# Moving a Q projection group behind the Wo projection, and fillers a few steps forward, in a fused attention and FFN layer

### What does this kernel compute?

```python
# x: (16, 2048, 1024) f32; 16 heads of 64
q = einsum('bsm,hmd->bhsd', x, kernel[0]); k, v likewise with kernel[1], kernel[2]
attn = softmax(einsum('bhsd,bhtd->bhst', q, k) * scale)
out = einsum('bsf,fm->bsm', heads(einsum('bhst,bhtd->bhsd', attn, v)), WO)
x = layernorm(x + out)
x_prev = x shifted by one position, zero first
xr = mu_r * x + (1 - mu_r) * x_prev
xk = mu_k * x + (1 - mu_k) * x_prev
ffn = sigmoid(xr @ W_r.T) * (square(relu(xk @ W_k.T)) @ W_v.T)
x = layernorm(x + ffn)
```

### What does the change do?

Two edits. First, the first Q group of a tile (t > 0) is emitted after the Wo projection of the tile before and its casts, on TensorE's queue and on VectorE's, where it was emitted ahead of them. The two helpers for Wo and for its casts become one; they were always called one after the other. Second, for t > 0, the 17 fillers of the FFN are due 6 steps earlier and the last 5 (second layer norm) 4 steps earlier.

```diff
                 emit_wo_pairs(prev)
-                emit_wo_casts(prev)
                 last_ycast[0] = prev["yadds"]
...
                 u["aba_free"] = wo_last
                 u["yadds"] = nv
-
-            def emit_wo_casts(u):
                 wait("v", c_vg, c_vg.n)
                 ycast = 0
                 for op in range(0, 8, 2):
...
+                if prev is not None and t > 0:
+                    emit_wo_pairs(prev)
                 u["nxb"] = kv_nxb0[0] if t == 0 else xra_nxb[0]
                 use4[0] = True
                 q_group(t, 0, qev, u)
-                if prev is not None and t > 0:
-                    emit_wo_pairs(prev)
-                    emit_wo_casts(prev)
                 for oc in range(1, 8):
                     fillers.append((2 * oc - 1, mk_q(oc)))
...
-                        steps = [50 + 3 * i for i in range(17)]
-                        steps += [100 + 2 * i for i in range(5)]
+                        steps = [44 + 3 * i for i in range(17)]
+                        steps += [96 + 2 * i for i in range(5)]
...
         emit_wo_pairs(prev)
-        emit_wo_casts(prev)
         last_ycast[0] = prev["yadds"]
```

### What did one profiled run look like?

The page is one execution under the profiler, slowest core; times in us unless marked ns, Lnnn a source line. Parts: engine busy times, 40 slices in busy tenths (PEclk is TensorE's granted clock), DMA queues, the critical chain, the costliest instruction groups (busy, mean ns, idle before and its releaser), DMA issues.

```text
span 2726.0 us, 30096 instructions; the slowest of 8 cores (2710.8 to 2726.0 us)
## 1 busy us (share of the span) xinstructions
PE 2107.0 (77%) x10176; PEld 711.9 (26%) x10176; DVE 834.7 (31%) x1369; ACT 1244.9 (46%) x1441; POOL 20.1 (1%) x27
## 2 busy tenths in 40 slices
PE   0027898888988898889667989888889888979835
PEld 0003322222322232223223323232223232323212
DVE  0002300150435043404362204134244323423355
ACT  0000078557455745664400364837564746474511
POOL 0000000000000000000000000000000000000000
PEclk9998998889988899899878989888998898889867
DMA  9972300000330032001302102200130013001201
GB/s 174 203 194 31 67 27 1 10 23 1 89 113 1 2 103 98 1 29 65 108 16 31 62 31 78 63 32 1 63 109 31 1 63 108 32 1 63 93 31 62
DMA packets 85135, 157.23 MB, mean 58 GB/s; under 512 B 1984, under 2 KB 16384, under 8 KB 84992
## 3 DMA queue, kind: packets, MB, share of 16 engines
q1 hardware_dynamic: 61968, 123.84, 14.0%
q0 software_dynamic: 23024, 31.47, 7.7%
HBM read 155.31 MB, written 31.46 MB: 69 GB/s over the span
## 4 chain that ended last, share of the span: by engine, by line
PE 54%; ACT 19%; DVE 11%; DMA 9%; issue 7%; ACTq 1%; DVEq 0%; POOL 0%; SPq 0%; POOLq 0%
PE psg L99 27%; ACT pb L109 12%; PE pspv L99 11%; PE psden L99 10%; ACT lta L109 5%; DMA ws<-wts 4%; PE psa L99 3%; PE psb L99 3%; DMA wsc<-ws 3%; DVE xka L118 2%; DMA aba<-xT 2%; DVE stv L118 2%; DVE rg L118 1%; DVE xra L118 1%; DVE recb L118 1%
## 5 line engine op out<-in xcount | busy, mean ns | idle before, releaser
L109 ACT ACTIVATE pb<-psb 128x1024 bf16<-128x1024 f32 x512 | 524.3, 1024 | 400.1 <-PE psden L99 203.4
L109 ACT ACTIVATE pb<-psa 128x1024 bf16<-128x1024 f32 x512 | 523.3, 1022 | 353.1 <-PE psa L99 352.0
L99 PE MATMUL pspv<-pb,vtb 128*64 128x512 bf16 x2048 | 430.8, 429 | 24.5 <-DVE aba L118 24.4
L99 PE MATMUL psden<-pb,cstb 128*32 128x512 bf16 x2048 | 413.8, 413 | 0.0
L99 PE MATMUL psg<-xra,ws 128*128 128x512 bf16 x1320 | 350.1, 418 | 26.9 <-DVE qtb L118 20.9
L99 PE MATMUL psg<-aba,ws 128*128 128x512 bf16 x632 | 160.3, 409 | 236.1 <-DMA ws<-wsc 189.3
L99 PE MATMUL psa<-qtb,ktb 64*128 64x512 bf16 x1024 | 214.5, 403 | 85.1 <-ACT pb L109 82.8
L118 DVE TENSOR_TENSOR aba<-pspv,rsb 128x512 bf16<-128x512 f32 x64 | 44.3, 692 | 761.5 <-ACT rsb L109 760.5
L99 PE MATMUL psb<-qtb,ktb 64*128 64x512 bf16 x1024 | 207.0, 398 | 63.6 <-ACT pb L109 63.6
L99 PEld LDWEIGHTS pspv<-pb,vtb 128*64 128x64 bf16 x2048 | 111.0, 109 | 289.8 <-issue 289.7
L99 PEld LDWEIGHTS psg<-xra,ws 128*128 128x128 bf16 x1320 | 127.4, 104 | 223.0 <-issue 116.7
(11 more groups left out here) (100 smaller groups left out, 1594.9 us busy)
## 6 DMA issues: line engine op xcount, KB each, us to landing
ws<-wsc SPq DMA_DIRECT2D x36, 2048.0 KB, 9.6
ws<-wts POOLq DMA_DIRECT2D x8, 2048.0 KB, 25.2
y<-xT SPq DMA_DIRECT2D x8, 2048.0 KB, 10.8
outT<-outb SPq DMA_DIRECT2D x32, 512.0 KB, 3.2
wsc<-ws SPq DMA_DIRECT2D x7, 2048.0 KB, 13.8
aba<-xT POOLq DMA_DIRECT2D x8, 1024.0 KB, 8.3
xra<-xT POOLq DMA_DIRECT2D x6, 1024.0 KB, 11.0
cstf<-cst SPq DMA_DIRECT2D x1, 96.0 KB, 2.4
```

The lines of the kernel that those rows point to most:

```text
L99: i = e.matmul(_o, _l, _r, start=_st, stop=_sp, tile_position=_tp, skip_group_check=True)
L109: i = e.activation(_o, _i, _f, scale=_s, bias=_b)
```

### How fast was the old version?

| | |
|---|---|
| time, median of 3 runs | 2726.59 us (2722.5 to 2727.96) |
| profiled execution, time | 2727.77 us |
| profiled execution, span of the slowest core (core 3) | 2726.0 us |
| spans of the 8 cores | 2710.8 to 2726.0 us |
| TensorE matmuls busy | 2107.0 us (77%) |
| ScalarE busy | 1244.9 us (46%) |
| VectorE busy | 834.7 us (31%) |
| chain that ended last | PE 54%, ACT 19%, DVE 11%, DMA 9%, issue 7% |
| mean granted TensorE clock, core 3 | 0.895 of full speed |

### What was predicted before the run?

The prediction took VectorE to decide at the seam: net 6.9 us for four seams and 5.2 for two, 38 us, plus zero for the filler steps. It forecast 2763 us, 1.3% slower, range 2740 to 2783.

### Did it help?

The edit cost 2.6% of the run time.

The changed kernel takes 2798.95 us (median of 10 runs) against 2727.48 us for the kernel before, measured beside it: a ratio of 1.0265 with a 95% interval of 1.0253 to 1.0276. It is 71 us slower, nearly twice the 36 us that were forecast, and above the range. Executions in which the cores of one die had a lower clock (3 of 10 before, 2 of 10 after) are left out of the ratios, here and in the experiments, where each ratio is against the kernel before measured beside it.

What follows compares the result with a forecast made beforehand.

Steps and rivals of the forecast that it cites:

- The wait at the seam between two tiles: Before tiles 1 to 3: first scores wait for Q's eviction behind VectorE's casts, 11.2 us later, or 9.5 at tile 2.
- What comes back: Filler Q groups no longer wait 1.22 us for a Wo add and 3.06 us for a cast: 4.3 us a seam.
- The forecast for the seams, 38 us: Six seams, later scores less what comes back: net 6.9 us for four seams and 5.2 for two, 38 us.
- "I count zero" for the steps: Fillers in attention move 6 and 4 steps forward with the same spacing; steps without a filler stay as many: zero cost.
- The way to "not slower": ScalarE-bound steps before the first r group dearer than the tail's: 38 us recovered, 2722 us; chances 0.07 faster, 0.06 within 0.2%.

### Why the direction was right and the size wrong

**The main cause.** The kernel became 71 us (2.65%) slower by two separate costs. With the new order alone it was 1.69% slower (46 us on 2727), because the eviction of a tile's first Q group stood behind sixteen casts and squares in VectorE's queue and the first scores waited for it. With the new steps for the fillers (the work injected between the steps of attention) alone it was 1.41% slower (38 us), because two FFN groups came to stand where each costs ScalarE and TensorE their time in series and TensorE's clock falls behind them, and because the places given up returned little. The two add to 84 us, 13 more than the change cost, while the intervals of the three ratios leave room for about 8. By the starts of the exps (the activations that mark the steps of attention), averaged over the cores, they add to 43 + 37 = 80 us against 74; most of that difference lies in exps 63 to 91, which took 69.7 us with the steps alone and 69.0 in the changed kernel. Why is open.

**The wait at the seam between two tiles: right.** The forecast put the first scores 11.2 us later in four seams and 9.5 in two (10.6 on average), since the Wo projection would end when it ended before and the Q eviction would stand behind the casts. Measured: 11.4 us on average, 9.9 and 9.8 in the two seams where the Q group had waited for the PSUM bank of aba, and 12.2 in the other four. When the one cast was put ahead of the sixteen, with TensorE's new order kept, the time went back to that of the kernel before (ratio 1.0000, 0.9982 to 1.0018). The strongest rival, that TensorE loses by no longer running Q beside the end of attention, is thereby out as the cause of the loss: without that overlap the seam was still 2.6 us longer than before, but the first eight exps gave 2.6 us back. The Trainium skill (PSUM — Partial Sum Buffer, "Engine vs sequencer instructions") says that VectorE's queue is strictly first in, first out; the trace agrees: the eviction started at 1108.77, 9.0 us after its group had ended.

**What comes back: right, slightly low.** The forecast had 4.3 us a seam, from filler Q groups that no longer wait for a bank. Measured: 5.0 us over the first eight exps. The forecast for the seams, 38 us, compares with 43 us from the starts of the exps with the new order alone, and with 46 by the measured time.

**"I count zero" for the steps: wrong, and the step that failed.** The argument was that with equal spacing the number of steps without a filler stays the same. It does, but a place has its own price, and the term put at nothing was 38 us. Fillers are held back while the end of a head pair is pending, so most due steps fall into the same places whether or not they are moved by 6. Of the 17 places, 15 stayed; the change gave up one after exp 94 and the one beside the end of a head pair behind exp 97, and took two after exps 43 and 46.

- *The two new places* cost 6.8 us (exp 43 to 49: 5.9 us before, 12.7 with the steps moved), 3.4 us each: in a stretch bound by ScalarE the exp that could run waits 1.5 us for the group's matmuls, then for its three activations. In the kernel before, groups two steps apart behind the end of a head pair ran their matmuls beside the activations of the group before them. With the second group put two steps behind the first it cost 2.0 us.
- *The low clock behind them* costs 2.8 us more (exp 49 to 51: 6.7 us before, 9.5 moved). With two of the three activations left out of both groups, TensorE's two waits of 1.4 us went, the granted clock there was 1.00 instead of 0.62, and the stretch took 6.6 us; the whole kernel was then within its noise of the kernel before (0.26% slower, -0.13 to 0.65%) instead of 1.41% slower.
- *The places given up* return only 3.1 us (exps 91 to 109), 1.5 of them behind exp 99, where the later fillers of the layer norm had been. The late place had held a pair of groups, worth 3.6 us (with two such pairs gone, exps 91 to 97 took 5.9 us instead of 13.0). The one beside the end of the head pair had held the layer norm's statistics for 1.5 us (exp 97 to 99: 9.2 us with them, 7.7 without), since ScalarE and TensorE wait for each other there anyway. Moved to stand alone after exp 91, the statistics and the filler behind them made exps 91 to 97 as long (12.9 us) as two pairs had (13.0 us); 1.9 us of this is TensorE's wait for VectorE's squares of the last FFN pair, which had been ready in the old place. With the statistics and the layer norm left at their old steps and everything else moved, the loss was 0.91% instead of 1.41%.

6.8 + 2.8 - 3.1 = 6.5 us a tile, 39 us for six tiles, against 38 us measured for the steps alone.

**The way to "not slower": wrong in sign.** It supposed that steps in the gap before the FFN groups are dearer than those at the tail, so that filling them earlier would win 6 us a tile. By the starts of the exps both cost 0.98 us a step without a filler. What counted was the price of a filler in each place: the two new ones cost 9.6 us a tile with the low clock behind them, and those given up returned 3.1.

### What carries over to other kernels?

When work is moved ahead in one queue, look at what it is put behind in the queue of the engine that evicts it: a single eviction of 0.7 us behind 9 us of casts that nobody needed yet cost 1.69% here, while the new order of nine matmul groups cost nothing net, and it can be cured by itself. When fillers are moved, don't count them, price the places: list where each filler really lands before and after, and take each place's cost from the distance between two marks of the bounding engine with and without a filler. In this kernel a place was cheapest where two engines already waited for each other (1.5 us for the statistics), and dear alone in a stretch that another engine bounds (3.4 us for one FFN group). Look also at how close a filler comes to the work that it needs: the statistics gained a wait of 1.9 us by being moved.

### What did the hardware show that was not expected?

The granted clock of TensorE fell without any long wait. In the 14.6 us before it fell, in the changed kernel, TensorE was busy for 10.5 us (4.67 of 6.10, 5.06 of 6.50 and 0.76 of 2.00), its gaps were at most 1.44 us, and the clock then stood at 0.62 on average for the next 4.5 us, a mixture of the 1.2 and 2.4 GHz levels. Without the two waits of 1.43 us it was busy for 13.4 of the 14.6 us up to the same f32 matmuls, and the clock stayed at 1.00. The Trainium skill (TensorE: Matmul & The Clock Gate, "What's actually happening") says that the clock follows how busy the engine has been recently. Read so, short gaps can add up to a fall, and this pair of traces agrees. That is not the whole of it: with the new order alone the clock fell in the same stretch in 21 of 48 cases, and in the kernel before, with the same instructions there, in none. In tile 2 of the first sequence on core 3, for one, TensorE was busy for 9.85 of 11.0 us and waited at most 0.80 us in both kernels, and the clock fell in one of them. What decides between them is open.
